# A six-stage decoder on one core: biases of two local attentions moved off TensorE, and the fp8 stage rebuilt

### Which function is being tuned?

```python
x = x + L0_attn(layernorm(x))          # 16 heads of 32, window of 33 tokens
x = x + L0_xattn(layernorm(x), ctx)    # 16 heads of 32, blocks of 128, own block and the one before
...
x = x + L1_ffn(layernorm(x))           # fp8 feed-forward

def L0_attn(x, w_qkv, b_qkv, w_out, b_out):
    qkv = x @ w_qkv.T + b_qkv
    ...                                # windowed softmax attention of q, k, v -> ctx
    return ctx @ w_out.T + b_out

def L0_xattn(query, key, value, W_out, b_out):
    ...                                # block-local softmax attention -> x
    return x @ W_out.T + b_out

def L1_ffn(x, weight, weight_scale, bias):          # FP8_MAX = 448, FP8 = float8_e4m3fn
    amax = max(abs(x), axis=-1)
    x_scale = maximum(amax, 1e-12) / FP8_MAX
    A = (x / x_scale).astype(FP8).astype(x.dtype) * x_scale
    return A @ (weight.astype(x.dtype) * weight_scale).T + bias
```

### What does the change do?

The biases of q and k in window attention and of both output projections leave TensorE. For q and k, ScalarE makes a float32 copy of the PSUM values with the bias added and a second copy as the high part, and VectorE subtracts in SBUF. The output biases are broadcast over 128 partitions, and GpSimd adds them to the residual rows at the start of each sequence. The bias of v stays a matmul. In the fp8 stage the coarse grid and the second half of the fine grid go to ScalarE, the statistics of the next sequence stand between the tiles of this one, GpSimd's bias addition waits until all normalised rows are made, the fp8 weights are loaded first, and the loops over sequences are unrolled.

```diff
+def out_bias_gpsimd(pool, n, o, b):
+    for t in range(NT):
+        rows = n.residual_rows(pool, b, t)
+        pool.tensor_tensor(rows, rows, o.bias, ALU.add).then_inc(o.biased, 1)
...
 def out_projection_tensor(pe, n, o, b):
...
-                             start=(i == 0), stop=(i == 3 * chunks - 1 and o.bias is None))
-        if o.bias is not None:
-            last = pe.matmul(n.psum[:, o.first_bank + t % 4, :], n.consts.ones[:, 0:P], o.bias, start=False, stop=True)
+                             start=(i == 0), stop=(i == 3 * chunks - 1))
...
 def out_projection_vector(dve, n, o, b):
...
+        if o.biased is not None:
+            dve.wait_ge(o.biased, NT * b + t + 1)
...
 def window_attention(nc, consts, psum, x_in, x_out, dram):
...
-                      [(bias[m][:, :], dram[f"l0_b{m}"]) for m in "qkvo"])
+                      [(bv[:, :], dram["l0_bv"])], also_load=bias_loads)
...
+                pool.wait_ge(rows_loaded, 32)
+                pool.tensor_scalar(bqk[:, 0, :], bqk[:, 0, :], DH ** -0.5, 1.0, ALU.mult, ALU.mult).then_inc(bias_scaled, 1)
                 with pool.Fori(0, B - 1) as b:
+                    out_bias_gpsimd(pool, n, o, b)
                     norm_gpsimd(pool, n, b + 1)
...
-                        pe.matmul(bank, bw[:, m * P:(m + 1) * P], consts.ones[:, 0:512],
-                                  start=False, stop=True).then_inc(projected, 1)
+                        last.then_inc(projected, 1)
...
-                        act.activation(out[0], bank, ACT.Copy, scale=scale).then_inc(proj_hi, 1)
+                        if i < QK_ITEMS:
+                            if i >= 2:
+                                act.wait_ge(proj_lo, ITEMS * b + i - 1)
+                            m, which = (i % (2 * KC)) // 2, i // (2 * KC)
+                            act.activation(full[:, i % 2, :], bank, ACT.Identity, bias=bqk[:, which, m:m + 1],
+                                           scale=scale).then_inc(full_ready, 1)
+                            act.wait_ge(full_ready, QK_ITEMS * b + i + 1)
+                            act.activation(out[0], full[:, i % 2, :], ACT.Copy).then_inc(proj_hi, 1)
+                        else:
+                            act.activation(out[0], bank, ACT.Copy, scale=scale).then_inc(proj_hi, 1)
...
+                        if i < QK_ITEMS:
+                            dve.tensor_tensor(out[1], full[:, i % 2, :], out[0], ALU.subtract).then_inc(proj_lo, 1)
...
 def block_attention(nc, consts, psum, x_in, x_out, dram):
...
                 with pool.Fori(0, B - 1) as b:
+                    out_bias_gpsimd(pool, n, o, b)
                     norm_gpsimd(pool, n, b + 1)
...
 def fp8_ffn(nc, consts, psum, x_in, x_out, dram):
...
             def _(pool):
-                with pool.Fori(0, B) as b:
+                pool.wait_ge(loaded, 32)
+                for b in range(B):
                     norm_gpsimd(pool, n, b)
+                    pool.wait_ge(n.xn_ready, NT * (b + 1))
                     for t in range(NT):
                         rows = n.residual_rows(pool, b, t)
                         pool.tensor_tensor(rows, rows, bias[:, :], ALU.add).then_inc(biased, 1)
...
+                def grids(b, t):
+                    s, turn = t % 2, NT * b + t
+                    if turn >= 2:
+                        act.wait_ge(widened, turn - 1)
+                        act.wait_ge(merged, turn - 1)
+                    act.wait_ge(scale_step, SCALE_STEPS * (b + 1))
+                    act.activation(coarse[:, s, :], xn[:, t, :], ACT.Copy, scale=half_inv[:, t:t + 1],
+                                   saturate=False).then_inc(coarsened, 1)
+                    act.wait_ge(added, turn + 1)
+                    act.activation(squares[:, s, :], rounded[:, s, :], ACT.Square, bias=unround[:, :]).then_inc(squared, 1)
+                    act.activation(fine[:, s, :], rounded[:, s, :], ACT.Identity, bias=unround[:, :]).then_inc(fined, 1)
+                for b in range(B):
                     for t in range(NT):
-                        act.wait_ge(fined, NT * b + t + 1)
-                        act.activation(rounded[:, t % 2, :], fine[:, t % 2, :], ACT.Square).then_inc(squared, 1)
+                        grids(b, t)
                         if t >= 1:
-                            evacuate(act, b, t - 1)
+                            evacuate(b, t - 1)
...
-                with dve.Fori(0, B) as b:
-                    norm_moments(dve, n, b)
...
+                for t in range(NT):
+                    norm_stats(dve, n, 0, t)
+                norm_aggregate(dve, n, 0)
+                for b in range(B):
+                    rows(b)            # normalised rows, maxima and scales, as before
+                    shift(b, 0)        # rounded = xn * half_inv + ROUNDER
                     for t in range(NT):
                         if t + 1 < NT:
-                            quantize(b, t + 1)
+                            shift(b, t + 1)
+                        if b + 1 < B:
+                            norm_stats(dve, n, b + 1, t)
                         merge(b, t)
                         if t >= 2:
                             residual(b, t - 2)
+                        if b + 1 < B and t == NT - 1:
+                            norm_aggregate(dve, n, b + 1)
                     for t in range(NT - 2, NT):
                         residual(b, t)
```

More of the change, by code:

```diff
@@ L370, with __init__ @@
 class OutProjection:
-    def __init__(self, ot, wo, bias, projected, first_bank=0):
-        self.ot, self.wo, self.bias, self.projected = ot, wo, bias, projected
-        self.first_bank = first_bank
+    def __init__(self, ot, wo, projected, first_bank=0, bias=None, biased=None):
+        self.ot, self.wo, self.projected = ot, wo, projected
+        self.first_bank, self.bias, self.biased = first_bank, bias, biased
+def out_bias_gpsimd(pool, n, o, b):
+    for t in range(NT):
+        rows = n.residual_rows(pool, b, t)
+        pool.tensor_tensor(rows, rows, o.bias, ALU.add).then_inc(o.biased, 1)
 def out_projection_tensor(pe, n, o, b):
@@ L670, in window_attention, with bias_loads @@
         wq, wk, wv, wo = ([sb(f"wa_w{m}{p}", [P, KC, D], F16) for p in range(2)] for m in "qkvo")
-        bias = {m: sb(f"wa_b{m}", [BIAS_P, D], F16) for m in "qkvo"}
+        bv, bo = sb("wa_bv", [BIAS_P, D], F16), sb("wa_bo", [P, D], F32)
+        bqk = sb("wa_bqk", [P, 2, KC], F32)
+        rows_loaded = sem("wa_bias_rows_loaded")
+        def bias_loads(sp):
+            sp.dma_start(bqk[:, :, :], dram["l0_bqk"].rearrange("p (i m) -> p i m", m=KC)).then_inc(rows_loaded, 16)
+            sp.dma_start(bo[:, :], dram["l0_bo"].to_broadcast([P, D])).then_inc(rows_loaded, 16)
         n = Norm(nc, sb, sem, "wa", consts, psum, width=PADDED, first=HALF_WIN)
@@ L688, in window_attention @@
                            norm_steps=[2 * t + 4 for t in range(NT)])
-        o = OutProjection(ot=ot, wo=wo, bias=bias["o"][:, :], projected=sem("wa_out_projected"))
+        o = OutProjection(ot=ot, wo=wo, projected=sem("wa_out_projected"), bias=bo[:, :], biased=sem("wa_biased"))
+        full = sb("wa_full", [P, 2, 512], F32)
+        bias_scaled, full_ready = sem("wa_bias_scaled"), sem("wa_full_ready")
         qscale = 1.0 / (WS * DH ** 0.5)
@@ L757, in project @@
                         m, half = (i % (2 * KC)) // 2, i % 2
-                        wt, bw = (wq, bias["q"]) if i < QK_ITEMS // 2 else (wk, bias["k"])
+                        wt = wq if i < QK_ITEMS // 2 else wk
                         cols = slice(HALF_WIN + half * 512, HALF_WIN + half * 512 + 512)
[L760 to L763, removed]
-                        pe.matmul(bank, bw[:, m * P:(m + 1) * P], consts.ones[:, 0:512],
-                                  start=False, stop=True).then_inc(projected, 1)
+                        for j, (k, (p, q)) in enumerate((k, term) for k in range(KC) for term in TERMS):
+                            last = pe.matmul(bank, wt[p][:, k, m * P:(m + 1) * P], n.xt[q][:, k, cols],
+                                             start=(j == 0), stop=(j == 3 * KC - 1))
+                        last.then_inc(projected, 1)
                     else:
@@ L772, in project @@
                                           start=(k == 0 and (p, q) == (0, 0)), stop=False)
-                        pe.matmul(bank, valid[:, cols], bias["v"][:, :],
+                        pe.matmul(bank, valid[:, cols], bv[:, :],
                                   start=False, stop=True).then_inc(projected, 1)
@@ L803, in sequence @@
                         dve.wait_ge(proj_hi, ITEMS * b + i + 1)
[L804 to L805 removed]
+                        if i < QK_ITEMS:
+                            dve.tensor_tensor(out[1], full[:, i % 2, :], out[0], ALU.subtract).then_inc(proj_lo, 1)
+                        else:
+                            dve.scalar_tensor_tensor(out=out[1], in0=bank, scalar=scale, in1=out[0],
```

(112 more changed lines are left out.)

6 lines of the change are left out of this document (4 added, 2 removed).

### Where does the old version spend its time?

One profiled execution on the slowest core, in us unless ns is written; L12 is line 12 of the kernel. 1 busy time (PEld: TensorE's weight loads), 2 busy tenths in 40 slices (PEclk: granted clock), 3 DMA queues, 4 the chain that ended last, 5 costly groups with the idle time before them and its releaser, 6 DMA issues. The chain is left out here.

```text
span 4027.2 us, 80612 instructions
## 1 busy us (share of the span) xinstructions
PE 3254.7 (81%) x31163; PEld 1896.3 (47%) x31312; DVE 2787.4 (69%) x4071; ACT 2233.2 (55%) x4222; POOL 808.2 (20%) x1397
## 2 busy tenths in 40 slices
PE   6999999968999744799868888988798879988533
PEld 2636363645666433455434554555454544554211
DVE  4727272676877566444368997799778987899488
ACT  2717171665766421333247886688668876788111
POOL 1101010032321033122012232122312232222112
PEclk9999999979999867899979999999899989999855
DMA  2010101042131146122169999999999999999532
GB/s 105 2 64 2 64 10 34 23 179 95 40 122 43 69 167 213 70 71 73 39 166 199 188 193 185 214 191 195 193 214 186 195 189 191 194 194 191 131 125 83
DMA packets 1198255, 513.85 MB, mean 128 GB/s; under 512 B 1102380, under 2 KB 1103404, under 8 KB 1195832
## 3 DMA queue, kind: packets, MB, share of 16 engines
q1 hardware_dynamic: 1194664, 496.14, 56.2%
q0 software_dynamic: 3216, 12.58, 0.9%
HBM read 168.87 MB, written 65.01 MB: 58 GB/s over the span
## 5 line engine op out<-in xcount | busy, mean ns | idle before, releaser
L1874 DVE SCALAR_TENSOR_TENSOR ca_halves<-ca_probs,ca_inv,ca_halves 128x1024 f16<-128x1024 f32 x512 | 654.6, 1278 | 171.5 <-ACT ca_halves L1803 166.8
L1803 ACT ACTIVATE ca_halves<-ca_probs,ca_inv 128x1024 f16<-128x1024 f32 x512 | 585.8, 1144 | 164.3 <-DMA ca_pt<-ca_halves 159.3
L1868 DVE TENSOR_REDUCE ca_neg_max<-banks 128x1 f32<-128x1024 f32 x512 | 622.3, 1216 | 62.2 <-PE banks L1688 61.9
L1795 ACT ACTIVATE ca_probs<-banks,ca_neg_max 128x1024 f32<-128x1024 f32 x512 | 568.1, 1110 | 100.0 <-DVE ca_neg_max L1868 97.6
L1688 PE MATMUL banks<-ca_kt,ca_qt 64*128 64x512 f16 x3072 | 395.1, 392 | 137.4 <-ACT ca_probs L1795 127.3
L1708 PE MATMUL banks<-ca_pt,ca_v 128*64 128x256 f16 x6144 | 397.1, 281 | 10.4 <-DMA ca_pt<-ca_halves 8.6
L1708 PEld LDWEIGHTS banks<-ca_pt,ca_v 128*64 128x64 f16 x6144 | 325.1, 112 | 119.3 <-issue 99.4
L1649 POOL TENSOR_SCALAR ca_inv<-ca_total 128x1 f32<-128x1 f32 x512 | 100.0, 195 | 1166.8 <-ACT ca_probs L1795 1164.8
L1688 PEld LDWEIGHTS banks<-ca_kt,ca_qt 64*128 64x128 f16 x3072 | 135.4, 96 | 332.7 <-issue 128.2
L1652 POOL TENSOR_TENSOR ca_inv<-ca_inv,ca_minus_one 128x1 f32<-128x1 f32 x512 | 281.8, 550 | 42.6
L589 ACT ACTIVATE ba_probs<-banks,ba_neg_max 128x256 f32<-128x256 f32 (+1 forms) x512 | 194.5, 476 | 99.8 <-DVE ba_neg_max L611 98.9
(11 more groups left out here) (330 smaller groups left out, 5643.9 us busy)
## 6 DMA issues: line engine op xcount, KB each, us to landing
ca_w<-ca_w_parts SPq DMA_DIRECT2D x32, 768.0 KB, 5.3
wa_x<-in_x SPq DMA_DIRECT2D x32, 256.0 KB, 5.0
wa_ring<-in_x SPq DMA_DIRECT2D x32, 256.0 KB, 3.0
x_after_window_attention<-wa_ring SPq DMA_DIRECT2D x32, 256.0 KB, 2.0
ba_x<-x_after_window_attention SPq DMA_DIRECT2D x32, 256.0 KB, 5.3
ba_kt_stage<-in_ctx_t SPq DMA_DIRECT2D x4, 2048.0 KB, 8.4
ba_v_stage<-in_ctx SPq DMA_DIRECT2D x4, 2048.0 KB, 13.7
ba_ring<-x_after_window_attention SPq DMA_DIRECT2D x32, 256.0 KB, 3.0
```

The costliest lines, as they stand in the source:

```text
L1795: act.activation(probs[:, slot, :], scores(i), ACT.Exp, bias=neg_max[:, slot:slot + 1], accum_out=total[:, slot:slot + 1]).then_inc(exped, 1)
L1803: act.activation(halves[:, slot, 0, :], probs[:, slot, :], ACT.Copy, scale=inv[:, slot:slot + 1]).then_inc(split_hi, 1)
L1868: dve.tensor_reduce(out=neg_max[:, slot:slot + 1], in_=scores(i), axis=X_AXIS, op=ALU.max, negate=True).then_inc(maxed, 1)
L1874: dve.scalar_tensor_tensor(out=halves[:, slot, 1, :], in0=probs[:, slot, :], scalar=inv[:, slot:slot + 1], in1=halves[:, slot, 0, :], op0= ...
```

### How long did it take before?

| what | value |
|---|---|
| time before, median of 3 runs | 4021.47 us (4011.47 to 4024.37) |
| the profiled execution's own time | 4028.95 us |
| its span in the trace | 4027.2 us |
| mean granted TensorE clock | 0.91 |
| busy: PE / DVE / ACT / POOL | 81% / 69% / 55% / 20% |
| window attention | about 0 to 720 us |
| fp8 stage | 3794.8 us to the end |

### What was predicted before the run?

TensorE was taken to bound window attention's projections and VectorE the fp8 stage. About 50 us from the attentions and 46 us from the fp8 stage (30 + 23 - 12, with 5) made about 96 us: 3925 us, range 3896 to 3958.

### Faster or slower?

Run time went down by 2.4%.

The changed kernel took 3925.49 us (median of 4 runs, 3912.07 to 3930.46), against 4022.92 us for the kernel before in the same series: a ratio of 0.9756, 95% interval 0.9723 to 0.9789, or 97 us less. Its profiled execution has a span of 3926.5 us and a mean granted clock of 0.92. The time, the direction and the size came out as forecast; single terms of the forecast were off by about 10 us at most and partly cancelled, and much of what follows is on that.

The account below looks back on a forecast made before the run.

Parts of the forecast that it names:

- two sums: Local attentions: 128 items and tiles at 0.4 us, about 50 us; fp8 stage: 30 + 23 - 12, with 5, about 46 us.
- The price of a bias product: TensorE in both local attentions: 0.4 us saved per item or output tile, 128 in all, about 50 us.
- the change of operand: Window attention's projections: its going too raises the saving from the bias product's 0.32 us to 0.4 us per item.
- ScalarE's second pass per item: Window attention's projections: the pass of about 0.6 us fits well within an item's time.
- GpSimd's additions: Local attentions: the output bias additions come long before the residual rows need them.
- VectorE's rows beside GpSimd: Fp8 stage: moving GpSimd's addition behind the normalised rows frees about 7.5 us per sequence, 30 in all.
- the late addition holds VectorE again: Fp8 stage: additions still left when the tiles begin hold VectorE some 3 us per sequence, 12 in the sum.
- The heads of the sequences: Fp8 stage: 7.6 us from first statistics to first row; three of four heads go between tiles, 23 us.
- a tile that gives up two passes and takes a statistics pass: Fp8 stage: VectorE loses two passes of about 0.4 us per tile and takes one of 0.6, nearly even.
- The last term: Fp8 stage: 5 us gained by earlier loading and the last sequence.
- The strongest way to a slower kernel: Fp8 stage: ScalarE's grids, merge and evacuation chain serially, 6 us per tile, +86 us; slower kernel's chance 0.03.

### Why was the prediction right, and where its sum was off?

The forecast was 3925 us from two sums, 50 us in the two local attentions and 46 us in the fp8 stage. The kernel took 3925.49 us. The main cause of the measured gain is that one engine set the pace in each of the changed parts, and the change took work and waiting off that engine. In the attentions TensorE lost 128 bias products of about 0.42 us each: one item of window attention's projections (twelve matmuls and, before, the bias product) went from 3.01 to 2.59 us. In the fp8 stage VectorE lost stalls behind GpSimd, two of its passes per tile and the waits at the heads of three sequences: the stage went from 232.4 to 181.5 us, and VectorE's busy time in it from 195.7 to 155.1 us. With the fp8 stage alone rebuilt, the kernel took 3971.9 us, 52.5 us less than the kernel before; the rest of the 97 us, 45 us by these totals, belongs to the attentions. By the stages it is more: two traces with the old attentions and four with the new differ by 58 us in the mean of these two stages.

The mechanisms were right; that the total fell within 1 us of the forecast is luck. In the two profiles the attentions gained 61 us and the fp8 stage 51, 112 us together where 96 were forecast, and the three stages with the same code took 11 us longer in the second one.

- The price of a bias product, taken as 0.4 us, held: 128 x 0.42 is 54 us. The two stages became 44.5 and 16.6 us shorter in the profile, a little more than the products. One part of the rest is that TensorE's first projection started at 38.42 us instead of 40.50, which would fit the preparation of three of four biases that went too; nothing tested it. The forecast gave "the change of operand" as the reason for the part beyond the matmul; a run of the kernel before with the same products on 128 rows instead of 33 bears it out, 3988.3 against 4029.06 us, with an item at 2.80 us. The Trainium skill ("TensorE: Matmul & The Clock Gate", section "LDWEIGHTS (loading the stationary operand)") says that the time of a weight load goes by its columns and not by its rows; the trace agrees for the load itself, 92 ns on 33 rows and 98 ns on 128, but the height decided whether the load ran ahead of the matmul.
- ScalarE's second pass per item, said to fit, did: it waited for TensorE ahead of 62 of the 64 items, 1.24 us each while the stream ran. GpSimd's additions, said to come long before they are needed, did too: VectorE's residual rows in the two attentions waited for TensorE and never for GpSimd.
- VectorE's rows beside GpSimd, 30 us: they fell from 45.1 to 14.9 us. That the late addition holds VectorE again, 12 us: the shifts grew by 6.5 us, the three scales that meet it by 6.3 us together. The net, 17 us by these rows, was measured as 13.5 us, the price of putting the addition back beside the rows; the rows then took 42.1 us and not 45.1. The Trainium skill ("SBUF — State Buffer", section "Who interferes with whom") says that VectorE's scalar operations in a two-port mode and GpSimd take turns on a shared pair of ports, whole instructions at a time; the trace agrees in that eight rows and eight additions side by side took 11.29 and 11.07 us, 1.4 us for one of either, where they take 0.47 and 1.26 us apart. That 1.4 us is less than the sum of the two no run here explains. The reductions behind the rows did not slow down (4.83 us for eight, with or without an addition beside them).
- The heads of the sequences, 23 us, and a tile that gives up two passes and takes a statistics pass, "nearly even": both held when they are read together, as the forecast did. Three heads of 7.57 us went, and a tile went from 3.29 to 3.17 us; from the first merge of a sequence to its last 20.5 us passed where 20.7 did before. By edits the gain is shared otherwise: with the statistics put back at the head the stage took 8.9 us more, and with both grids put back on VectorE 21.7 us more. The moved statistics still cost VectorE 0.59 us in each of 24 tiles, 14 of the heads' 23 us; that the tiles did not grow by it is the gain of the two passes that left them.
- The last term, 5 us for earlier loading and the last sequence, was too small, and it is part of why the stage gained more than the 46 us of the forecast. The last sequence has no statistics in its tiles; most of these took 2.58 instead of 3.29 us, and from its first merge to its last 16.9 us passed instead of 20.7, 3.8 us less. The first statistics began 12.2 us after the stage's first load instead of 15.9 us, since the weights are decoded while the other loads are still under way: VectorE now stands idle for 4.67 us behind the decoding until the last of them lands, where it used to decode after that. These two make 7.5 us. The three parts that were put back one at a time (the addition, both grids, the statistics) make up 44.1 of the stage's 50.9 us; the loading order and the unrolled loops were not tested by themselves.
- The strongest way to a slower kernel, a serial chain through ScalarE, merge and evacuation with 6 us per tile, did not come: a tile took 3.17 us with statistics and 2.58 us without, and it grew to 3.90 us when ScalarE was relieved of both grids, so VectorE set it.

The untouched cross attention took 1775.6 us in the trace before and 1786.9 us after. It took between 1775.6 and 1786.9 us in seven traces with the same code, 1779.0 us in the mean of the three with bias products ahead of it and 1782.5 us in that of the four without. So no effect of the change is shown, though one of a few us is not excluded; the 11 us are a tenth of the gain, and they show how easily single totals mislead here.

### What carries over to other kernels?

Before moving a pass off the head of a loop, ask what is hidden: here the waiting was hidden between the tiles, but the passes cost the engine that bounds the tiles the same there, so that of 23 us of heads the move by itself won 9. Work of that engine is saved only by moving it to another one: the two passes that went to ScalarE were worth 22 us. Where a small product (a bias, a mask) breaks a stream of full-height matmuls, try padding its operands to full height before removing it: here that alone took 41 us off the kernel before (31 to 48 us by its interval; all its bias products were padded, also those that the change leaves in place), with 35 us of it in window attention. And when parts of a kernel vary by 10 us from run to run, judge a part by the length of its own stage, not by the total, and hold even that against traces of the same code: the fp8 stage differed by up to 2.5 us between two such traces, window attention by up to 9.

### What did the runs show of the hardware?

- A matmul of 33 rows within a stream of matmuls of 128 rows cost 0.42 us; the same product on 128 rows cost 0.21 us. Its weights were not loaded ahead, nor were those of the matmul behind it.
- Operations of only 8 numbers per partition can be held by GpSimd's additions nearly as long as one addition lasts: 1184 ns instead of 231 ns for a scale, beside additions of 1.26 us.
- VectorE's subtraction with both inputs in SBUF was held too, where GpSimd added the output bias at the start of window attention: three in 4.90 us, against 0.69 us each later. It cost TensorE nothing there: its row of 96 matmuls was unbroken.
- ScalarE's passes with a pointer operand lasted 711 ns, but followed each other every 0.61 us (3776.92 to 3777.53 in the first tile), so the sum of their durations overstates what they hold.
